# A four-layer graph network on one core: layer 0's preparation put beside the second sort, layer 3's turns put behind the second pair of slots, chunks of 16 slots in every layer

## What was changed

There are three parts.

1. A class `Front` takes over `read_sorted` for `by_dst` and layer 0's whole preparation. Its methods are called behind each of the 104 batches of the second sort, with the batch's number n, on ACT, PE and DVE; its DMAs are issued by SP. `turns` writes these three engines' batches out one by one, in place of the hardware loop; POOL keeps its loop. Reading and masks lie at n = 0 to 21, the norm's sums and squares at 22 to 26, the weights at 20 to 28, the root at 31. Tile t starts at n = 34 + 8t // 3: ACT normalises there, PE transposes one batch later, ACT copies and DVE adds the residual two later, PE multiplies three later, DVE writes the row four later. The last row is written behind batch 102. PSUM comes from the two banks of the histograms, so one tile's product is there at a time. What stays after the sort is `read_sorted` for `by_src`; layers 1 to 3 call the old preparation, now `norm_and_product`.
2. `CS = 16` in every layer: layers 0 and 2 had 32.
3. In layer 3 `turn_scores`, `turn_ends` and `turn_carry` are issued after the second pair of a group of four slots instead of between the pairs (`LATE`); `turn_back` stays.

```diff
+        front = Front(nc, sig, sb, first, C, T, [hist[g].sums for g in graphs])
+        place_edges(nc, sig, sb, ps, second, C, B, T, None, front)
+    read_sorted(nc, sig, sb, ps, second, C)
-        place_edges(nc, sig, sb, ps, second, C, B, T, None)
-    for g in graphs:
-        read_sorted(nc, sig, sb, ps, g, C)
...
+            if front is not None and eng_front is not None:
+                for i in range(trips):
+                    for quarter in range(Q):
+                        for part in parts:
+                            part(i * Q + quarter, quarter, i)
+                        eng_front(eng, i * Q + quarter)
+                return
...
+class Front:
+    def tile_at(self, t):
+        return 34 + t * 8 // 3
...
+    def scalar(self, act, n):
...
+        for t in range(T):
+            par = t % 2
+            if n == self.tile_at(t) + 2:
+                act.wait_ge(S["tile_turned"].sem, S["tile_turned"].at(t + 1))
+                if t >= 2:
+                    act.wait_ge(S["product"].sem, S["product"].at(t - 1))
+                act.activation(self.hT[:, par, :, :], self.by_lo[:, 0:2 * P].rearrange("p (k q) -> p k q", k=2), ACT.Copy).then_inc(S["copied"].sem, 1)
+            if n == self.tile_at(t):
+                act.wait_ge(S["steps"].sem, self.shift_at)
+                if t >= 2:
+                    act.wait_ge(S["tile_turned"].sem, S["tile_turned"].at(t - 1))
+                    act.wait_ge(S["residual"].sem, S["residual"].at(t - 1))
+                act.activation(self.hst[:, par, :], xres[:, t, :], ACT.Relu, bias=self.shift[:, t:t + 1],
+                               scale=self.rstd[:, t:t + 1]).then_inc(S["staged"].sem, 1)
+    def tensor(self, pe, n):
...
+        for t in range(T):
+            par = t % 2
+            if n == self.tile_at(t) + 3:
+                pe.wait_ge(S["copied"].sem, S["copied"].at(t + 1))
+                if t >= 1:
+                    pe.wait_ge(S["evacuated"].sem, S["evacuated"].at(t))
...
+                for k in range(2):
+                    ins = pe.matmul(self.by_other[:, 0:CH + 8], self.hT[:, par, k, :], self.wall[:, k, :], start=k == 0, stop=k == 1)
+                ins.then_inc(S["product"].sem, 1)
+            if n == self.tile_at(t) + 1:
+                pe.wait_ge(S["staged"].sem, S["staged"].at(t + 1))
...
+                for k in range(2):
+                    ins = pe.transpose(self.by_lo[:, k * P:(k + 1) * P], self.hst[:, par, k * P:(k + 1) * P], ident[:, :])
+                ins.then_inc(S["tile_turned"].sem, 1)
+    def vector(self, dve, n):
...
+        if n in range(22, 27):
+            ts = slice((n - 22) * 5, (n - 21) * 5)
+            link(dve.tensor_reduce(self.total[:, ts], xres[:, ts, :], X, ALU.add))
+            link(dve.tensor_scalar(self.nmean[:, ts], self.total[:, ts], -1.0 / CH, None, ALU.mult))
...
-    CS = 32 if HS == 4 else 16
+    CS = 16
...
+    LATE = (NC == 2, NC == 2, NC == 2, False)
...
-                            if AT[k] == i - 1:
+                            if AT[k] == i - 1 and not LATE[k]:
...
+                    if c + 1 < NCH:
+                        for k, turn in enumerate(turns):
+                            if AT[k] == i - 1 and LATE[k]:
+                                turn(c + 1)
```

More of the change, by code:

```diff
@@ L514, in place_edges, with _, turns @@
         trips = g.cols // (Q * B)
-        def turns(eng, parts, beside):
+        if front is not None:
+            front.place(c2)
+            @block.sync
+            def _(sp):
+                front.sync(sp)
+        def turns(eng, parts, beside, eng_front=None):
             def batches(i, ps):
@@ L566, in _ @@
             table(0, 0, 0)
-            turns(act, [ahead(diagonals, 2), ahead(table, 1), records], [])
+            turns(act, [ahead(diagonals, 2), ahead(table, 1), records], [], front and front.scalar)
         @block.tensor
@@ L607, in _ @@
             count(0, 0, 0)
-            turns(pe, [ahead(spread, 1), look, ahead(count, 1)], [lambda n, quarter, i: other.count(pe, n, quarter % 2)])
+            turns(pe, [ahead(spread, 1), look, ahead(count, 1)], [lambda n, quarter, i: other.count(pe, n, quarter % 2)], front and front.tensor)
         @block.vector
@@ L644, in _ @@
             onehots(0, 0, 0)
-            turns(dve, [before_in_column, ahead(onehots, 1), place], [lambda n, quarter, i: other.onehots(dve, n, quarter % 2)])
+            turns(dve, [before_in_column, ahead(onehots, 1), place], [lambda n, quarter, i: other.onehots(dve, n, quarter % 2)], front and front.vector)
         @block.gpsimd
@@ L669, in place_edges @@
         gate.base += Q * trips
+        if front is not None:
+            front.close()
 def read_sorted(nc, sig, sb, ps, g, C):
@@ L807, in gat_layer_in, with norm_and_product @@
     ROW = FROM + HS
-    own = sb("own_scores", [P, T, HS], F32, lc)
-    feats = nc.dram_tensor(f"feats{n}", [NT, ROW], F32, kind="Internal").ap()
+    own = K["own0"] if n == 0 else sb("own_scores", [P, T, HS], F32, lc)
+    feats = K["feats0"] if n == 0 else nc.dram_tensor(f"feats{n}", [NT, ROW], F32, kind="Internal").ap()
+    if n > 0:
+        norm_and_product(nc, sig, sb, ps, A, K, n, convs, heads0, wide, row0, own, feats)
+    with ExitStack() as c:
+        acc = sb("acc", [P, T, NC * max(wide) + (HS if n == 1 else 0)], F32, c)
+        stream_edges(nc, sig, sb, ps, K, n, g, convs, heads0, row0, own, feats, acc)
+        if n == 3:
+            finish_last(nc, sig, sb, ps, A, K, convs, acc, out)
+        elif n == 1:
+            finish_global(nc, sig, sb, ps, K, convs, acc)
+        else:
+            finish_layer(nc, sig, sb, ps, A, K, n, convs, acc)
+def norm_and_product(nc, sig, sb, ps, A, K, n, convs, heads0, wide, row0, own, feats):
+    N, T, NT, LAST = K["N"], K["T"], K["NT"], K["LAST"]
+    xres, ident = K["xres"], K["ident"]
+    NC = len(convs)
+    FEAT = NC * CH
+    HS = sum(c[1] for c in convs)
+    WALL = FEAT + 2 * HS
+    FROM = sum(wide)
+    ROW = FROM + HS
     steps, roots = sig("norm_steps"), sig("norm_roots")
```

249 lines of the change are left out of this document (229 added, 20 removed).

## What the kernel has to compute

```python
h = jnp.maximum(_layernorm(x, axis=-1), 0.0)
x = x + _L0_gnn_ref(h, edge_index, W, att_src, att_dst, bias)

# _L0_gnn_ref(x, ...), H = 4 heads of C = 64
h = (x @ W.T).reshape(N, H, C)
a_s = jnp.einsum('nhc,hc->nh', h, att_src)
a_d = jnp.einsum('nhc,hc->nh', h, att_dst)
e = jax.nn.leaky_relu(a_s[src] + a_d[dst], NEG_SLOPE)
m = jax.ops.segment_max(e, dst, num_segments=N)
p = jnp.exp(e - m[dst])
denom = jax.ops.segment_sum(p, dst, num_segments=N)
alpha = p / (denom[dst] + 1e-16)
out = jax.ops.segment_sum(alpha[:, :, None] * h[src], dst, num_segments=N)
return jax.nn.elu(out.reshape(N, H * C) + bias) + x
```

## Where the time went without the edit

| | us |
|---|---|
| median of 3 runs (lowest, highest) | 4839.82 (4831.98, 4845.45) |
| the profiled execution: its own time | 4839.27 |
| its span in the trace | 4837.5 |
| mean granted clock of TensorE in it | 0.702 of full speed |

### Profiler output for the unedited kernel

How to read it: one execution, slowest core, us unless ns; L and a number is a source line. 1 busy time by engine, 2 the same in 40 slices (tenths; PEclk the granted TensorE clock), 3 DMA queues, 4 the chain that set the end, 5 groups by cost and what they waited for, 6 DMA issues and landing times. The chain is left out here.

```text
span 4837.5 us, 75613 instructions
## 1 busy us (share of the span) xinstructions
PE 3143.0 (65%) x14588; PEld 2278.2 (47%) x14668; DVE 3130.4 (65%) x10392; ACT 2247.6 (46%) x8908; POOL 2855.6 (59%) x2739
## 2 busy tenths in 40 slices
PE   1588875777614666654777774466652677778776
PEld 0366664665512444443554453244431456566565
DVE  5887775666544555564777765476665477777776
ACT  0355554555422443344666664243334255555555
POOL 0377776777706777733777761777770265555532
PEclk9855556555556777676767767677776788888889
DMA  1000000000014444423454541444450476666641
GB/s 51 1 2 2 2 2 2 2 2 2 2 47 132 133 132 126 126 53 97 138 145 138 146 113 62 125 132 132 121 115 4 162 204 182 180 177 175 178 110 62
DMA packets 235835, 449.09 MB, mean 93 GB/s; under 512 B 80264, under 2 KB 132390, under 8 KB 235110
## 3 DMA queue, kind: packets, MB, share of 16 engines
q0 software_dynamic: 130816, 317.16, 25.1%
q1 hardware_dynamic: 104752, 128.89, 8.2%
HBM read 416.04 MB, written 29.80 MB: 92 GB/s over the span
## 5 line engine op out<-in xcount | busy, mean ns | idle before, releaser
L1239 POOL DMA_INDIRECT rows.4<-feats,by_dst_other.1 x464 | 506.2, 1091 | 537.8 <-issue 321.2
L1239 POOL DMA_INDIRECT rows.2<-feats,by_dst_other.1 x464 | 495.4, 1068 | 281.3 <-POOLq L976 140.2
L1239 POOL DMA_INDIRECT rows.1<-feats,by_dst_other.1 x464 | 493.4, 1063 | 280.7 <-POOLq L976 139.6
L1239 POOL DMA_INDIRECT rows.3<-feats,by_src_other.1 x448 | 476.4, 1063 | 256.9 <-issue 129.2
L658 POOL DMA_INDIRECT by_dst_records<-r_rec.1,r_idx.1 x448 | 443.8, 991 | 160.4 <-issue 127.7
L658 POOL DMA_INDIRECT by_src_records<-r_rec.2,r_idx.2 x416 | 413.9, 995 | 144.1 <-issue 113.4
L1455 ACT ACTIVATE rows.4<-rows.4,xres.1 128x65 f32<-128x65 f32 x1856 | 447.9, 335 | 0.9
L1455 ACT ACTIVATE rows.2<-rows.2,e_prob.2 128x33 f32<-128x33 f32 x1856 | 397.9, 314 | 0.0
L1370 PE MATMUL m_p.4<-rows.4,xres.1 128*128 128x264 f32 x1044 | 337.3, 451 | 30.9 <-issue 18.5
L1351 PE MATMUL m_p.3<-rows.3,m_oh.3 128*128 128x260 f32 x896 | 314.5, 505 | 13.9 <-DVE rows.3 L1604 13.0
L1622 DVE TENSOR_TENSOR acc.4<-acc.4,m_p.4 128x528 f32 x261 | 183.5, 703 | 198.3 <-PE m_p.4 L1387 155.9
(11 more groups left out here) (763 smaller groups left out, 8262.7 us busy)
## 6 DMA issues: line engine op xcount, KB each, us to landing
e_line.1<-by_dst_own_row SPq DMA_DIRECT2D x29, 512.0 KB, 5.0
e_line.2<-by_dst_own_row SPq DMA_DIRECT2D x29, 512.0 KB, 4.4
e_line.4<-by_dst_own_row SPq DMA_DIRECT2D x58, 256.0 KB, 5.2
e_line.3<-by_src_own_row SPq DMA_DIRECT2D x28, 512.0 KB, 5.0
xres.1<-by_dst_masks SPq DMA_DIRECT2D x232, 48.0 KB
e_mask.2<-by_dst_masks SPq DMA_DIRECT2D x29, 320.0 KB
rows.1<-feats,by_dst_other.1 POOLq DMA_INDIRECT x464, 2.8
rows.2<-feats,by_dst_other.1 POOLq DMA_INDIRECT x464, 3.9
```

The source lines that it names most:

```text
L1239: pool.indirect_dma_start(out=rows[:, s % RING, :], out_offset=None, in_=feats, in_offset=bass.IndirectOffsetOnAxis(ap=g.other[:, s:s + 1] ...
```

## Timing with the edit

Change in run time: -3.9%.

The changed kernel takes 4650.57 us (median; 4643.10 to 4659.41) against 4839.82 before: a ratio of 0.9611, 95% interval 0.9588 to 0.9633, 189 us less. Forecast were 4675 us and 165 less. The profiled execution took 4643.10 us, the shortest of its four.

A forecast was written before the change was run, and what follows sets the result against it. POOL was taken to bound the second sort and the streams of layers 0 to 2, no single engine layer 3. 4839.3 - 97.5 - 21 - 45 = 4675.8, forecast as 4675 us, range 4610 to 4740.

The forecast's parts named there:

- -97.5 forecast: Front: 102.5 us of serial stages go, the second sort grows by 5 (bounds 0 and +35).
- PE's work: Second sort: the front's tiles add 0.9 us per batch at clock 0.52, making PE busy 4.9 of 5.39 us.
- over 450 was forecast: Sign in the profile after: PE busy for over 450 us in the second sort, against 416.57 before.
- The rule on the shared port: Second sort, rival: DVE's two-input or copying operations delay scatters by their own length, 30 us instead of 5: 4700, chance 0.04.
- -21 forecast: Streams of layers 0 and 2: chunks of 16 shorten the tails; bounds -23 to +25.
- Layer 0's -8: Layer 0's stream: tail 37.9 instead of 46.7 us as in layer 1, -9, less a little for the chain.
- Layer 2's -13: Layer 2's stream: its tail of 26.6 us for eight groups loses four of them, saving 13.
- The cost of the more frequent chain: Layers 0 and 2: the chain comes 29 times instead of 15, 6.9 us each, just paid from layer 2's 108.0 us wait.
- near 10 had been forecast: Sign: DVE's waits for rows in layers 0 and 2 near 10 us; at zero DVE has become the bound.
- I take the 56.3 less a little lateness: Layer 3: PE's 56.3 us wait for the score goes, less some lateness of the turns: -45, 1.6 us per chunk.
- its upper bound: Layer 3's gain at most 56.3 plus half of DVE's 149.6 us wait for closings, about 130.

The follow-up runs named there:

- the front alone: The changed kernel with chunks of 32 in layers 0 and 2 and layer 3's turns between the pairs, as before: 4743.61 us, ratio 0.9799.
- these additions: The changed kernel with one extra, unused DVE addition of two SBUF tensors behind each of 102 batches of the second sort: 4663.84 us.
- the version with spread picks: The changed kernel with four own-score picks behind each group of slots and layer 3's turns back between the pairs: 4605.33 us, ratio 0.9518.
- all four turns late: The changed kernel with four picks behind each group of slots, and layer 3's turn back also put behind the second pair: 4632.88 us.
- either half of the late turns: The kernel before with only layer 3's turn of the scores late, 4771.84 us, or only its ends and carry late, 4782.85 us.
- slices of four: The changed kernel with layer 3's own-score picks four behind each group of slots, instead of eight behind the second and third: 4604.28 us, ratio 0.9507.
- the extra matmuls: The kernel before with eight unused identity matmuls on PE ahead of layer 3's turn of the scores: 4821.33 us, ratio 0.9962.

## Looking back

### Why the prediction was right, and where it was wrong

**Part 1** was right in size and reason by the runs: -97.5 forecast, -97 measured for the front alone. In both profiles the second sort did not grow at all (558.4 and 557.9 us), and ACT's wait at the records gave what the front took; with the two stages gone that makes 104. The two profiled executions were the shortest of their runs, 7 and 11 us under the medians, and in which stage the others took longer no trace shows. PE's work was counted rightly and what followed from it was not: the tiles' matmuls took 47.4 + 13.5 = 60.9 us, 2.4 for each of 25 tiles as forecast, but the granted clock of the stage rose from 0.52 to 0.63, and the sort's own matmuls took some 50 us less than before, the look-ups 156.9 after 174.8. So PE's busy time rose by 15 us only, to 431, where over 450 was forecast. The sum kept the old clock for all of the work; that term was mis-sized, on the safe side.

**The rule on the shared port** holds in the trace, and the price put on it was too high. The Trainium skill ("SBUF — State Buffer", section "SBUF: two separate sides") calls the port pair that DVE and GpSimd share an exclusive lock: whichever starts first has it for its whole instruction, and a DVE operation with two SBUF inputs takes part in that only against a GpSimd operation that reads SBUF. The trace agrees for these additions and the scatters, whose places (`r_idx`) lie in SBUF: 43 scatters waited until the addition was through. What was wrong is to count each addition whole, 30 to 72 us, where 11 were paid. For the change, whose front adds 45 us of DVE work of all kinds, none of it showed in the sum of the scatters: 412.45 against 413.93 us.

**Part 2** was right in reason, and somewhat too large: -21 forecast, -15 over all profiles. Layer 0's -8 met its -7. Layer 2's -13 became -8: its tail fell by 11.7 us, from 55.8 (the last gather of before began at 3618.42) to 44.1, but the gathers took 4 us more, 480.42 after 476.42, with 72 us more DVE work beside them. (The gathers of layer 2 took 478 to 486 us in the eight profiles with chunks of 16 and 475 to 477 in the six with 32; that the added DVE work holds them up was not tried apart.) The cost of the more frequent chain was bounded rightly: DVE's wait for rows fell to 37 and 23 us, where near 10 had been forecast, and not to zero.

**Part 3** was right in sign and wrong in its reason, and that the sum came out near is in part luck. The step that failed is "I take the 56.3 less a little lateness": it took PE's wait for the score as the price. In the kernel before a chunk with that wait in it takes 27.1 us at the full clock and 27.7 with the low clock behind the wait, so the wait and the low clock behind it are not what makes a chunk 31 us long. With the late turns the wait moved to the scaled rows, at 64.7 us; in the version with spread picks it stands at the score again, at 49.1 us, and the stream is as long as without it. What the runs show in its place are DVE's waits for PE's closings, which the forecast had in its upper bound only, by half. DVE's work is 646 to 655 us in every version, and its wait for closings goes with the stream: 149.6, 101.4, 32.6 and 12.7 us, in 840, 770, 720 and 720 us of streams of 900, 830, 782 and 783. (With all four turns late it waits for the probabilities instead.) These waits come from the lump of eight picks, which costs 2 us a chunk at the full clock, and from the low clock behind it, which costs nearly 3 us more in the kernel before and about 1 with the late turns. That the lump is a cause, that either half of the late turns gives most of their gain, and that they are worth nothing in sum without the lump, is shown by runs. That the late turns help in good part by shortening the low stretch behind the picks is read from the traces; no run changed that stretch alone, and why it is half as long with late turns stays open.

What lies between forecast and result is part 3: by the runs it gave 73 us for 45, the front 97 for 97.5, and 19 are left for part 2's 21.

### What to carry to other kernels

Where no engine is the bound, take the busiest engine whose work is the same in all versions and add up its waits: here the wait that cost was among them, and not the one that stood out on PE. Which of the waits costs, only a version without it shows. Work that is small but issued in a row (here eight picks) holds up whatever stands behind it in order; in slices of four the kernel was 46 us faster. Work put beside a stage that one engine's queue bounds is free as long as the other engines' waits for that queue are not used up, and these waits are the budget to read first. Two-input additions on DVE beside the scatters are the exception seen here: each holds up a scatter that begins under it until it is through.

### What was not expected of the hardware

A scatter that began under a two-input addition ended 0.84 to 0.86 us after it in all 43 cases, so a long addition can cost a scatter half a microsecond (1.49 in place of 0.98) or nothing, by where the scatter begins. The granted clock of a stage rose when PE got more to do: 0.52 to 0.63 in the second sort, and PE's busy time rose by 15 us only, for 61 us of the tiles' matmuls. And the same instructions ran in two kinds of chunks, 27.1 us at full clock and 30.7 at a mean of 0.83, in the same stream of the same execution; the extra matmuls removed one low stretch and lengthened another.
